# Where the sync queue issues the widening weights' load in a six-layer local-attention stage

### What is the reference?

```python
for i in range(6):
    # 16 heads of 64, windows of 64 rows with a look back of one window
    x = attn_layer(shift_tokens(x), Wqkv[i], q_scale[i], k_scale[i], Wo[i]) + x
    x = ffn_layer(shift_tokens(x), ln_g[i], ln_b[i], W1[i], b1[i], W2[i], b2[i]) + x

def shift_tokens(t):                     # the right half of the columns comes from the row before
    a, s = jnp.split(t, 2, -1)
    s = jnp.pad(s, ((0, 0), (1, 0), (0, 0)))[:, :-1]
    return jnp.concatenate([a, s], -1)

def ffn_layer(x, g, bln, W1, b1, W2, b2):
    xn = (x - mu) / jnp.sqrt(var + 1e-05) * g + bln
    a, gate = jnp.split(xn @ W1 + b1, 2, -1)          # W1: 256 x 1364, the widening
    return a * jax.nn.gelu(gate, approximate=False) @ W2 + b2      # W2: 682 x 256, the narrowing
```

### Which lines change?

The function that issued the widening's weights, the bias and the narrowing's weights is cut in two. The first part, with its wait on `f_full`, is called ahead of `shift(L, 0)`; the bias and the narrowing's weights stay behind it. It acts in the five layers after the first.

```diff
-            def ffn_weights(L, i):
+            def widening_weights(L, i):
                 sp.wait_ge(f_full, L)
                 k.load_layer_weights(sp, i, "w1")
+
+            def narrowing_weights(L, i):
                 sp.wait_ge(b2_done, L)
                 k.load_bias(sp, i)
                 sp.wait_ge(f2_full, L)
...
                 middle(L, 1)
+                if not first:
+                    widening_weights(L, i)
                 shift(L, 0)
                 if not first:
-                    ffn_weights(L, i)
+                    narrowing_weights(L, i)
```

### Where does the old version spend its time?

How to read it: one execution, slowest core, us unless ns; L and a number is a source line. 1 busy time by engine, 2 the same in 40 slices (tenths; PEclk the granted TensorE clock), 3 DMA queues, 4 the chain that set the end, 5 groups by cost and what they waited for, 6 DMA issues and landing times. The chain is left out here.

```text
span 2221.0 us, 51804 instructions
## 1 busy us (share of the span) xinstructions
PE 2064.1 (93%) x17400; PEld 1717.6 (77%) x17400; DVE 1716.8 (77%) x4874; ACT 1394.2 (63%) x4026; POOL 545.4 (25%) x317
## 2 busy tenths in 40 slices
PE   5999999999998989999799979997999979997988
PEld 4778877878875767888688868886888868886877
DVE  6787787786774788898689858986888868986883
ACT  3676576576572366766567646765676666764663
POOL 2111111111011523232323222322323222322220
PEclk9999999999999999999999989999999989998999
DMA  3000000000102110201110110211020112011010
GB/s 116 12 5 1 12 6 1 12 6 1 31 1 100 35 39 14 70 13 32 52 51 25 33 54 13 70 33 53 12 70 13 33 54 70 13 32 44 13 32 20
DMA packets 50017, 72.10 MB, mean 32 GB/s; under 512 B 9429, under 2 KB 36869, under 8 KB 49541
## 3 DMA queue, kind: packets, MB, share of 16 engines
q1 hardware_dynamic: 47429, 64.30, 9.6%
q10 hardware_dynamic: 2368, 4.98, 0.6%
HBM read 51.58 MB, written 2.10 MB: 24 GB/s over the span
## 5 line engine op out<-in xcount | busy, mean ns | idle before, releaser
L2652 POOL TENSOR_TENSOR rnorm<-norm_floor,half_loc 128x32 f32<-128x32 f32 x48 | 300.5, 6261 | 587.3 <-DVE norm_floor L2267 389.0
L1718 PE MATMUL ps_loc<-w_high,xT 128*128 128x512 f32 x1152 | 379.2, 410 | 0.7 <-ACT qk L2029 0.6
L2050 ACT ACTIVATE prob_loc<-prob_loc,top_loc 128x128 f32<-128x128 f32 x768 | 299.2, 402 | 43.5 <-DVE top_loc L2331 41.5
L718 ACT ACTIVATE prob<-prob,new_top 128x256 f32<-128x256 f32 x512 | 252.1, 495 | 0.0
L1718 PEld LDWEIGHTS ps_loc<-w_high,xT 128*128 128x128 f32 x1152 | 203.8, 188 | 51.3 <-issue 9.3
L2331 DVE CUSTOM_DVE_ANT_0 prob_loc<-ps_loc,const,rnorm 128x128 f32<-128x128 f32 x768 | 218.7, 344 | 27.6 <-PE ps_loc L1757 25.4
L1718 PE MATMUL ps_loc<-w_low,xT 128*128 128x512 f32 x576 | 228.5, 397 | 0.0
L923 DVE CUSTOM_DVE_ANT_0 prob<-ps_cross,bias 128x256 f32<-128x256 f32 x512 | 184.7, 420 | 20.9 <-PE ps_cross L494 11.3
L2042 ACT ACTIVATE qT_loc<-ps_loc 128x512 f32<-128x512 f32 x96 | 56.9, 598 | 228.9 <-PE ps_loc L1737 228.8
L1795 PE MATMUL ps_loc<-wo,qT_loc 128*128 128x256 f32 x768 | 169.8, 379 | 1.3 <-ACT qT_loc L2064 1.3
L1179 POOL TENSOR_TENSOR o<-o,alpha 128x1024 f32<-128x1024 f32 x32 | 61.0, 1906 | 427.9 <-DVE o L962 334.6
(11 more groups left out here) (214 smaller groups left out, 4955.6 us busy)
## 6 DMA issues: line engine op xcount, KB each, us to landing
w_raw<-in_ffn_Wqkv_dram SPq DMA_DIRECT2D x24, 512.0 KB, 5.7
w_raw<-in_ffn_Wqkv_dram SPq DMA_DIRECT2D x24, 256.0 KB, 3.9
wo<-in_ffn_Wo_dram SPq DMA_DIRECT2D x24, 256.0 KB, 3.6
v_mid<-v_even SPq DMA_DIRECT2D x24, 256.0 KB, 3.4
v_mid<-v_odd SPq DMA_DIRECT2D x24, 256.0 KB, 3.5
w<-in_ffn_W_dram SPq DMA_DIRECT2D x12, 341.0 KB, 3.9
w<-in_ffn_W_dram SPq DMA_DIRECT2D x6, 640.0 KB, 4.9
ctx_raw<-in_ctx_dram SPq DMA_DIRECT2D x12, 256.0 KB, 2.7
```

The source lines that it names most:

```text
L718: ins = act.activation(prob[:, t, h, :], prob[:, t, h, :], ACT.Exp, bias=new_top[:, t, h:h + 1], scale=-1.0, accum_out=chunk_sum[:, t, h:h ...
L1718: ins = pe.matmul(ps[:, DENSE + j % 2, :], xT[:, px, kk, t * P:(t + 1) * P], wqkv[pw][:, kk, col:col + 512], start=kk == 0 and n == 0, sto ...
L2050: ins = act.activation(pr, pr, ACT.Exp, bias=top[:, h, t:t + 1], scale=-1.0, accum_out=total[:, h, t:t + 1])
L2652: pool.tensor_tensor(rnorm[:, b % 2, t, :], norm2_floor[:, :], half[:, :], ALU.pow).then_inc(rnorm_done, 8)
```

### How long did it take before?

| what | value |
|---|---|
| median of 3 runs | 2220.77 us (2217.3 to 2221.8) |
| the profiled execution's own time | 2222.82 us |
| its span | 2221.0 us |
| TensorE matmul busy | 2064.1 us (93%) |
| VectorE busy | 1716.8 us (77%) |
| ScalarE busy | 1394.2 us (63%) |
| GpSimd busy | 545.4 us (25%) |
| DMA | 72.10 MB, mean 32 GB/s |

### What was predicted before the run?

TensorE bounds these layers, idling 63.9 us while ScalarE waits for the widening's weights. Idle time plus slow turns give 71 us; less 1 to 2 us of hidden waits, 2220.8 - 70 = 2151 us, range 2143 to 2162 us.

### What happened to the run time?

The kernel now needs 3.2% less time.

The kernel after takes 2148.10 us (median of 4 executions, 2147.32 to 2149.87) against 2221.28 us before (4 executions, 2217.3 to 2222.37). The ratio is 0.9675, with a 95% interval of 0.9658 to 0.9692. Lines of the kernel after are 4 higher than before, so L2091 answers to L2087 and L1741 to L1737.

The account below looks back on a forecast made before the run.

Parts of the forecast that it names:

- When the weights arrive: Between slots 0 and 1, layers two to six: weights issued at about 1052.4 land near 1060, ScalarE free near 1063.
- The idle time and the slow turn behind it: Between slots 0 and 1: TensorE regains 63.9 us idle plus 5 x 1.5 us of slow transposes, 71 us over five layers.
- Nothing is added: Shifted rows issued when they were; the weights' four issues take about 2 us; bias and narrowing's weights go some 2 us sooner.
- waits that the gap had hidden: Such as VectorE's on the shifted rows, with 14 us less; 1 to 2 us taken off the gain.
- The way to the other side: Weights' transfer delays shifted rows; VectorE stalls TensorE in slot 1, 15 us per layer, near 2226 us; given little.
- other slots show no such wait: Ground for giving the opposite outcome little: other slots, with the same lead, show no such wait.

### Why was the prediction right?

**The main cause.** In the five layers after the first, ScalarE copies the widening's weights ahead of the turned queries, in program order. Before, these weights left the sync queue only behind the attention sum and the shifted rows, ScalarE waited 22 to 23 us for them in each layer, and TensorE, whose banks the turned queries filled, stood still for 63.9 us in all. The change lets them leave as soon as their place is free, 15.5 us sooner against the output projection (0.35 us behind its start in place of 15.9 us), and TensorE's wait is gone, whole. Three runs show that this is the cause. With the old transfer order kept and only ScalarE's copies moved behind the queries, the gap was gone too, and the kernel took 2164.5 us. With the weights put ahead of the shifted rows but held until the attention sum, a wait of 33.8 us was left and the kernel took 2192.9 us, so the order against the rows is not what counts, but the time of arrival. With the weights put last on the queue, 2.8 us later than before, the wait grew to 78.1 us and the kernel took 2235.6 us.

**When the weights arrive.** The prediction had them issued as the output projection starts, landing 7.3 us later, with ScalarE free a little ahead of the first turned queries. Measured: issued 0.35 us behind that start, there 7.5 us later, ScalarE free 2.2 us ahead of the queries. Right, and the wait left the path whole as forecast.

**The idle time and the slow turn behind it.** The prediction summed 63.9 us of idle time and 5 x 1.5 us for transposes at a lower clock to 71 us. From the issue of a layer's last shifted rows to that of the next layer's second batch the five stretches took 629.1 us before and 558.7 us after, 70.4 us less. The idle time is as summed, and the 16 transposes behind the gap took 3.33 to 3.67 us in the five layers before, 8.1 us more in all than at 1.83 us, half of what all 32 take in one go; 7.5 us was forecast. The granted clock was 0.50 in the first 1.2 us behind the gap and 0.87 over 10 us before, and 1.00 over the same 10 us after. The Trainium skill, "TensorE: Matmul & The Clock Gate", section "What's actually happening", says that the array runs throttled by default, that activity lifts this, and that there are just two levels, 1.2 and 2.4 GHz; the trace agrees, with 0.50 behind the idle gap and 1.00 ten microseconds later.

**Nothing is added.** The prediction took off 1 to 2 us for waits that the gap had hidden, VectorE's on the shifted rows, now with 14 us less slack, for one. Idle time and slow turns measured 72.0 us together and 70.4 us were found, so 1.6 us are missing: the size is right. The reason is not. VectorE's waits on the rows went from 2.1 us in 5 waits to 3.4 us in 7, but in two of the five layers, with the same loss of slack, VectorE did not wait for them in slot 1 at all. It waited (0.13, 0.45 and 0.78 us) only in the three layers in which the rows themselves left 1.4 us later than before, which is the next point. That the size fits is luck in part. Bias and narrowing's weights went out 2.4 us sooner against the rows (2 us was forecast).

**What the prediction did not see.** It said that nothing is added and that the shifted rows are issued when they were, and did not ask where GpSimd's making of the low parts would fall. That used to run from 1076.24 to 1082.16 us, in the last of the gap and beside the slow transposes, with no long VectorE operation beside it. Now it runs beside VectorE's scaling of the keys, which took 2.60 us in place of 1.23 us in three of the five layers. VectorE had 2.28 us to spare behind it, but the attention sum, for which the shifted rows wait, comes right behind the scaling: in these layers the rows went out 1.4 us later against the start of the turn, VectorE waited for them, and TensorE waited 0.3, 0.7 and 0.7 us for VectorE, where it had no such wait in the other two layers. These 1.7 us are about the size of what is missing from the sum. With GpSimd's work moved into the busy middle of slot 1 the kernel took 2155.2 us, 7 us more.

**The total.** 2151 us was forecast and 2148.1 us measured. Of the 73.2 us between the medians the change's own part, 70.4 us, is read from one trace of each kernel. The rest is within what the kernels vary by ahead of all that the change touches: the first issue of shifted rows stood between 833.9 and 838.4 us in six traces in which nothing before it differs.

**The way to the other side.** The weights' transfer, ahead of the rows, was to delay these until TensorE stalls. It was over at 1054.80 us, 2.3 us before the rows were issued. Even with the weights issued just 2.1 us ahead of the rows, in the run that held them until the attention sum, VectorE waited for the rows no more than before, 2.1 us in 5 waits, though there a gap of 6.8 us in each layer still gave them time. The ground that the prediction gave, that other slots show no such wait, was misread: these 5 waits, 0.3 to 0.5 us each, lie in slot 3 of the first five layers.

### What carries over to other kernels?

A load's cost is set by who stands in line behind its consumer. Look for the engine whose wait ends on a DMA, then for what it would have done next, and for whether the wait on the issuing queue that holds the load is its own or that of something ahead of it. The arrival counts one for one until the first consumer behind it is ready, and then not at all, so compute that point before moving a load further. When a gap closes, ask what had run inside it undisturbed, what that will now run beside, and who waits for the operation that it slows: that an engine has time to spare does not mean that its results have.

### What did the runs show of the hardware that had not been expected?

A shorter gap is not cheaper in clock. Behind gaps of about 6.8, 13 and 15.6 us the same 16 transposes took 3.46 to 3.68, 3.33 to 3.67 and 3.67 to 3.68 us in the five layers, where they take 1.83 us behind none. By the five stretches from one layer's last issue of shifted rows to the second of the next, counted from the kernel after, what a gap cost beyond its own length is 1.9, 1.3 and 1.9 us a layer.

GpSimd's low parts and VectorE's scaling of the keys, each an operation on two tensors in SBUF, did not share time: one waited for the other. VectorE's 1.23 us became 2.60 us where GpSimd had started 0.12 us sooner (three layers), and stayed 1.23 us where VectorE had started first or at the same hundredth (two layers). In the second case GpSimd was the one held up: its part, started 0.41 us behind VectorE or with it, took 2.32 or 2.74 us in place of 1.63 us and ended 1.5 us behind VectorE's end. The Trainium skill, "SBUF — State Buffer", section "SBUF: two separate sides", says that the port pair which the two engines share is a lock held for a whole instruction and that whichever starts first has it; the trace agrees: in the third layer GpSimd's first part ran from 1279.15 to 1280.80 us, VectorE's operation ended 1.07 us behind that, and GpSimd's next part 1.5 us behind VectorE's.

The second issue of each batch's shifted rows, 0.5 KB, holds the sync queue for 4.6 us in the median, more than the four issues of 1.4 MB of weights (1.9 us), and 5.7 to 6.1 us with the weights right ahead of it. It was 4.7 of the 15.9 us by which the weights left behind the start of the output projection before.
